# Cross-attention and MoE kernel: router weights folded into the values weights ahead of the first score, batches 1 and 2 of the values there too, ScalarE sending the first negated maxima, head sums one beat on

## The chip, the cores and the metric

The kernel runs on the 8 cores of one Trainium2 chip, as one program with different inputs for each core. No core sends anything to another. The metric is the device time of the slowest core in microseconds, as a median of executions. "Engines" are TensorE (PE, with its weight loads PEld), VectorE (DVE), ScalarE (ACT), GpSimd (POOL) and SyncE (SP, which here only issues DMAs).

## The reference

`x` has 4 batches of 512 rows of 128; `ctx_768` has 4 batches of 154 rows of 96. Two blocks follow each other, each one a cross-attention and a feed-forward part, all with residuals and layer norms:

```
x = x + xattn0(layernorm(x), ctx)    # 16 heads of 8, softmax over 154 keys
x = x + moe0(layernorm(x))           # 8 experts, top 1, capacity 256, order of all 2048 rows matters
x = x + xattn1(layernorm(x), ctx)    # 8 heads of 64
x = x + moe1(layernorm(x))           # 16 experts, top 4 in groups, and a shared expert
```

`moe0` admits a row to its expert only if fewer than 256 earlier rows (of all batches) chose the same expert. So every core has to know the choice of all 2048 rows, though it writes only 256 of them. A choice needs the first attention of its row, and then logits `(x + attention @ Wo + bo) @ wg` centred over the 128 features.

## The kernel before, in words

Each core computes the first attention for all four batches (its own batch is number 0 in its own order), takes from it the expert that each row chooses, and does everything else for its own 256 rows.

**Jobs, tiles and beats.** The first attention is cut into 8 jobs, two for each batch (8 heads each). A job has 8 tiles of maxima (`maximum`, L782: scores in float16, 128 rows by 616 key columns in two matmuls, of which DVE takes 4 maxima per tile, L1248) and 10 tiles of scores (`score`, L796: transposed, 128 key columns by 512 queries), whose exponentials ACT takes (`exp`, L533). The negated maxima enter the score matmul as extra rows of the stacked queries `qst` (`asked`), which needs a transpose on PE (`maxima_turn`, L834), a copy with sign on ACT (`negm`, L562) and a DMA into four partitions of `qst` (L360). Three `unit`s of a job (L811) multiply exponentials with values; ACT evacuates (L568), PE turns (L841), DVE divides by the row sums (`normalise`, L1259 and L1265) and adds heads (`heads_sum`, L1272).

The order is written out by hand: PE, ACT and DVE each go through the same loop of "beats" from -18 to 91, ten beats to a job, and tables of beats (L69 to L92) say which step stands in which beat. In a beat, PE does the score first, then the maxima, then the rest. Beats below 0 hold the work ahead of the first score. Every engine runs its list strictly in order; semaphores join the lists.

**The values.** `values_in(b, half)` (PE, L699 to L716) makes the values of a batch in 8 windows of 36 columns, 4 for each half, at float32 (two records for each matmul). Batch 0 uses plain weights (`wkv`). Batches 1 to 3 need only the chosen expert, so their weights `wvr` hold, for each head, `Wv Wo` times the router's weights, 8 numbers for the 8 experts. Making `wvr` is a chain of its own: PE `center @ wg` (L938), ACT copy to `wgc` (L554), PE `woT @ wgc` (L941), ACT copy to `wogc` (L557), DVE copy of `wkv` into `wvr` and product `blk` (L1324, L1325), PE `wvT @ blk` (L968), DVE copy into `wvr` (L1330). It is spread from beat -5 to beat 3, and the values of batches 1, 2 and 3 stand in beats 10 and 11, 20 and 21, 39 and 40. Their results go through ACT (`values_in`, L505) into `v0`, which POOL has cleared. Batches 2 and 3 use the PSUM bank `MISC`, which turns of maxima and layer-norm turns use as well.

**Queries.** Batches 1 to 3 get their queries from `queries(b)` (L723); ACT takes the high half (L493), the low half of batch 1 comes from a correcting matmul (L923) and ACT (L548), those of 2 and 3 from DVE (L1208). SP writes them to DRAM and reads them back stacked (L338, L345). SP's queue is in order as well: 4 loads of stacked keys (L364), the high queries of batch 1 (2 writes), the negated maxima of job 0 (L360), the low queries of batch 1.

**A filler matmul** on zeros (L668) stands before the first score, and others elsewhere.

## Time and profile before

| | |
|---|---|
| median of 3 runs | 157.21 us (156.16 to 157.5) |
| profiled execution, its own time | 157.14 us |
| span of its slowest core (core 0) | 155.3 us |
| spans of cores 0 to 7 | 155.3, 153.6, 154.8, 154.0, 155.0, 153.5, 154.2, 152.8 us |
| busy share of the span, core 0 | PE 91%, PEld 51%, DVE 70%, ACT 55%, POOL 22% |
| chain that ended last | PE 65%, DVE 14%, DMA 8%, SP's queue 4%, issue 4%, ACT 3% |

```profile
PE   6799885799989998999999999889999999999892
PEld 1643722443634643345453432223648689977791
DVE  4697799666676656697598887656657587364882
ACT  3348622476366666684576666877330579316920
PEclk9999999569999999999999999999999999999999
```

Each digit is one of 40 equal slices of the span (3.9 us), in tenths: how busy the engine was, and for PEclk which share of full speed TensorE's clock was granted (9 is 90% or more). A busy PE is not PE at its peak, as the ends of matmuls are modelled.

### The profile page before, as it was taken

The page shows a single profiled execution, that of the slowest core. Times are in us where ns is not written, and L with a number is a line of the kernel's source. Part 1 is how long each engine was busy: PE and PEld are TensorE (multiplying, and loading weights), DVE is VectorE, ACT ScalarE, POOL GpSimd, SP SyncE. Part 2 cuts the span into 40 slices and gives each one's busy share as a digit, 9 for nine tenths or more (in the row PEclk, how much of TensorE's full clock was granted, in tenths as well). Part 3 has the DMA queues.
Part 4 walks back from the last instruction along what each step waited for, and adds up shares of the span by engine and source line. Part 5 has one row for each costly group of instructions (what it writes and reads, how often), then busy time and mean ns, then how long its engine had stood idle before and what let it go on. Part 6 is the DMA issues. An engine that isn't in the chain of part 4 may idle for free.

```text
span 155.3 us, 2669 instructions; the slowest of 8 cores (152.8 to 155.3 us)
## 1 busy us (share of the span) xinstructions
PE 141.3 (91%) x909; PEld 79.4 (51%) x909; DVE 108.9 (70%) x315; ACT 85.0 (55%) x185; POOL 34.6 (22%) x42
## 2 busy tenths in 40 slices
PE   6799885799989998999999999889999999999892
PEld 1643722443634643345453432223648689977791
DVE  4697799666676656697598887656657587364882
ACT  3348622476366666684576666877330579316920
POOL 5539984954000850000100000000000300001000
PEclk9999999569999999999999999999999999999999
DMA  4851216310338348105008122000000000000001
GB/s 95 200 207 33 76 23 138 100 41 0 101 64 316 101 128 246 44 0 164 0 2 263 59 49 78 2 4 0 0 0 0 4 0 0 0 4 2 0 0 34
DMA packets 7552, 10.01 MB, mean 64 GB/s; under 512 B 2060, under 2 KB 6148, under 8 KB 7412
## 3 DMA queue, kind: packets, MB, share of 16 engines
q1 hardware_dynamic: 6980, 9.34, 21.0%
q10 hardware_dynamic: 560, 0.52, 1.3%
q8 instruction: 7, 0.11, 0.3%
q14 instruction: 5, 0.04, 0.1%
HBM read 8.12 MB, written 1.67 MB: 63 GB/s over the span
## 4 chain that ended last, share of the span: by engine, by line
PE 65%; DVE 14%; DMA 8%; SPq 4%; issue 4%; ACT 3%; POOL 1%; DVEq 0%; ACTq 0%
PE banks L811 13%; PE banks L796 10%; PE banks L782 6%; DVE mx L1248 5%; DMA k_parts<-kp 4%; PE banks L714 3%; PE banks L1131 3%; PE banks L1066 3%; PE banks L1040 3%; PE banks L1160 2%; DMA wkv<-w_kv 2%; SPq L364 2%; PE banks L841 2%; PE banks L668 2%; PE banks L675 2%
## 5 line engine op out<-in xcount | busy, mean ns | idle before, releaser
L1248 DVE TENSOR_REDUCE mx<-banks 128x4 f32<-128x616 f32 x64 | 49.1, 796 | 18.3 <-PE banks L782 18.1
L533 ACT ACTIVATE pt<-banks 128x512 f32<-128x512 f32 x80 | 45.7, 596 | 23.2 <-PE banks L796 22.8
L796 PE MATMUL banks<-asked,keys 128*128 128x512 f16 x80 | 31.8, 401 | 1.7 <-DMA asked<-negm 0.9
L782 PE MATMUL banks<-keys,asked 128*128 128x308 f16 x128 | 28.0, 303 | 2.6 <-DVE mx L1248 2.5
L811 PE MATMUL banks<-pt,v 128*32 128x512 f32 x192 | 25.6, 605 | 0.0
L782 PEld LDWEIGHTS banks<-keys,asked 128*128 128x128 f16 x128 | 12.0, 101 | 13.7 <-DVE mx L1248 5.2
L796 PEld LDWEIGHTS banks<-asked,keys 128*128 128x128 f16 x80 | 8.2, 105 | 20.9 <-ACT pt L533 10.9
L444 POOL TENSOR_TENSOR rstd<-ve,consts_f 128x2 f32<-128x2 f32 x3 | 2.2, 719 | 72.3 <-DVE ve L1196 56.0
L413 POOL TENSOR_SCALAR xn<-xs,mv,rstd 128x128 f32<-128x128 f32 x12 | 9.6, 814 | 0.3
L668 PE MATMUL banks<-zeros 128*128 128x512 bf16 x24 | 8.6, 506 | 1.2 <-DVE zeros L1211 1.2
L568 ACT ACTIVATE oT<-banks 128x512 f32<-128x512 f32 x8 | 4.8, 597 | 8.1 <-PE banks L811 8.1
L441 POOL TENSOR_SCALAR xr<-xr,w_first_s 128x2048 f32<-128x2048 f32 x1 | 5.4, 5446 | 14.2 <-DMA xr<-xT 14.2
L811 PEld LDWEIGHTS banks<-pt,v 128*32 128x32 f32 x192 | 3.8, 108 | 5.7 <-issue 4.5
L714 PEld LDWEIGHTS banks<-wvr,ctx_wide 112*128 112x128 f32 x48 | 5.9, 191 | 1.3 <-issue 0.6
L714 PE MATMUL banks<-wvr,ctx_wide 112*128 112x36 f32 x48 | 6.1, 272 | 0.4 <-DVE qp L1208 0.3
L1382 DVE TENSOR_TENSOR mxr<-banks,lnT 128x256 f32<-128x256 f32 x8 | 3.3, 422 | 2.9 <-PE banks L871 2.6
L405 POOL TENSOR_TENSOR rstd<-ve,consts_f 128x4 f32<-128x4 f32 x4 | 4.1, 1021 | 4.9 <-DVE ve L1196 4.8
L1259 DVE RECIPROCAL rec<-banks 128x32 f32<-128x32 f32 x8 | 2.8, 351 | 3.2 <-PE banks L841 3.2
L668 PEld LDWEIGHTS banks<-zeros 128*128 128x128 bf16 x24 | 2.8, 121 | 4.4 <-issue 2.2
L841 PE MATMUL banks<-consts_f,oT 128*128 128x128 f32 x32 | 4.9, 276 | 0.1
L1191 DVE BATCH_NORM_STATS2 st<-xs 128x6 f32<-128x128 f32 x20 | 4.4, 278 | 0.9 <-DMA xs<-x 0.8
L1005 PEld LDWEIGHTS banks<-w_late_s,mxr 128*128 128x128 f32 x32 | 4.0, 191 | 1.7 <-issue 1.7
...
## 6 DMA issues: line engine op xcount, KB each, us to landing
...
```

The lines of the kernel that those rows point to most:

```text
L413: g.tensor_scalar(xn[:, b, i, :], xs[:, t, :], mv[:, t, 0:1], rstd[:, t:t + 1], ALU.subtract, ALU.mult).then_inc(s["ln_xnp"], 1)
L441: g.tensor_scalar(xr[:], xr[:], bo0c, None, ALU.add).then_inc(s["xr_bias"], 1)
L533: a.activation(pt0[:, t % PT, :], ps[SCORES[t % 2]], ACT.Exp, scale=SCALE0).then_inc(s["a_exp"], 1)
L568: a.activation(oT[:, k % 2, :], ps[VALUES], ACT.Copy).then_inc(s["a_oT"], 1)
L668: mm(ps[bank], zeros[:, 0:P], zeros[:], start=True, stop=True)
L714: last = mm(ps[VALUES_BANK[b]][:, w * n:(w + 1) * n], ctx_wide[:, b, WINDOW_AT[w]:WINDOW_AT[w] + P], weights[:, WINDOWS[w][1]], start=True ...
L782: last = mm(ps[MAXIMA[t % 2] + r][:, 0:2 * NK], qst[:, b, g, i * P:(i + 1) * P], kst[:, key_at(b, g), r * 2 * NK:(r + 1) * 2 * NK], start= ...
L796: mm(ps[SCORES[t % 2]], kst[:, key_at(b, g), j * P:(j + 1) * P], qst[:, b, g, :], start=True, stop=True).then_inc(s["a_s"], 1)
L811: last = mm(ps[VALUES][c:c + VW, :], v0[:, k // 2, 2 * (k % 2) + g, 2 * ENTRY[j, z]:2 * ENTRY[j, z] + 2] .rearrange("p a w -> p (a w)"), p ...
L841: last = transpose(ps[VALUES][:, q * P:(q + 1) * P], oT[:, k % 2, q * P:(q + 1) * P], ident)
L1040: last = mm(ps[MAXIMA[n % 2] + r][:, 0:2 * NK], rows1[:, i * P:(i + 1) * P], folded[:, 2 * g + r], start=True, stop=True)
L1248: v.reduce_max(mx[:, k % 2, :, m % 2, m // 2].rearrange("p (r a) -> p r a", r=2), banks[:, at:at + 2, 0:2 * NK].rearrange("p r (a k) -> p ...
```

## The change

Four things move; no result is computed in another way.

1. The chain that makes `wvr` goes from beats -5 to 3 to beats -18 to -14. ACT makes the last copy into `wvr` in place of DVE; POOL does the copy of `wkv` and the product `blk` in place of DVE, and clears `v0`, `asked` and `k1` after them. `wvT @ blk` uses bank 1.
2. The values of batch 1 go from beats 10 and 11 to -6 and -5 (bank 5), those of batch 2 from 20 and 21 to 0 and 1. The turns of maxima of jobs 2 and 3 no longer wait for them; that of job 1 waits for batch 2's.
3. The turn and the negation of job 0's maxima go from beats -7 and -6 to -8, ahead of the queries of batch 1 (-9 to -7) and their low half (-7 to -6), and ACT issues the DMA itself. The score's first wait is on that DMA alone.
4. `heads_sum` stands after the maxima of the beat behind `normalise`, and for job 5 behind the core's own choice; the turn of the attended rows, the logits and their turns stand one beat later (`ATT_TURN` to `LOGIT_TURN`, `ROWS_LOGITS` to `ROWS_IN`), behind the unit of their beat.

```diff
--- before.py
+++ after.py
@@ -69,25 +69,26 @@
 MAX_AT = [-18, -17, -16, -14, -13, -12, -10, -9]
 THIRD_MAX_AT = [-15, -14, -13, -12, -11, -10, -9, -8]
 MAX_TURN, MAX_OUT = -7, -6
-
-VALUES_AT = {(0, 0): -17, (0, 1): -16, (1, 0): 10, (1, 1): 11, (2, 0): 20, (2, 1): 21, (3, 0): 39, (3, 1): 40}
-VALUES_IN = {0: -15, 1: 12, 2: 22, 3: 41}
-FOLD_HEADS, FOLD_VALUES, FOLD_IN = 0, 2, 3
-ROWS_LOGITS, ROWS_OUT, ROWS_TURN, ROWS_IN = 45, 46, 47, 48
-BASE_AT, ROUTE_AT = {49: 1, 55: 2, 75: 3}, {30: 0, 50: 1, 68: 2, 85: 3}
+FIRST_TURN = -8
+
+VALUES_AT = {(0, 0): -17, (0, 1): -16, (1, 0): -6, (1, 1): -5, (2, 0): 0, (2, 1): 1, (3, 0): 39, (3, 1): 40}
+VALUES_IN = {0: -15, 1: -4, 2: 2, 3: 41}
+ROWS_LOGITS, ROWS_OUT, ROWS_TURN, ROWS_IN = 46, 47, 48, 49
+BASE_AT, ROUTE_AT = {50: 1, 56: 2, 76: 3}, {31: 0, 51: 1, 68: 2, 85: 3}
+HEADS_SUM = {JT * k + 15: k for k in range(2, 7)} | {JT * 7 + 14: 7}
 STATS_AT = {-7: 2, 2: 3}
-DIRECT_LOW, LOW1, LOW1_OUT = 2, -7, -7
+DIRECT_LOW, LOW1, LOW1_OUT = 2, -6, -6
 SUBTRACT_AT, SUBTRACTED_AT = {2: -18, 3: -17}, {2: -17, 3: -16}
 TURN_AT, TURNED_AT = {-14: 1, 5: 2, 15: 3}, {-13: 1, 6: 2, 16: 3}
-QUERIES_AT, HIGH_AT, LOW_AT = {-9: 1, 7: 2, 17: 3}, {-8: 1, 8: 2, 18: 3}, {9: 2, 19: 3}
+QUERIES_AT, HIGH_AT, LOW_AT = {-7: 1, 7: 2, 17: 3}, {-7: 1, 8: 2, 18: 3}, {9: 2, 19: 3}
 QUERIES_BANK = (None, 1, 0, 0)
 DIRECT_BANK = (1, 5, 4, 0)
 KEYS_BANK = 7
-VALUES_BANK = (5, 0, 0, 0)
-ROUTER_IN, ROUTER_FOLD = -5, -3
+VALUES_BANK = (5, 5, 0, 0)
+ROUTER_IN, ROUTER_FOLD, VALUES_FOLD = -18, -17, -14
 UNIT_AT = [6, 9, 11]
 VAL_OUT, VAL_TURN, NORM = 11, 13, 14
-ATT_TURN, ATT_OUT, LOGIT, LOGIT_OUT, LOGIT_TURN, ROUTE = 15, 16, 17, 18, 19, 20
+ATT_TURN, ATT_OUT, LOGIT, LOGIT_OUT, LOGIT_TURN, ROUTE = 16, 17, 18, 19, 20, 20
 FIRST_BEAT, LAST_BEAT = MAX_AT[0], JT * (JOBS - 1) + ROUTE + 1
 
...
                 stack_keys(a)
-            write_queries(1, 0)
-            load_negated(0)
-            write_queries(1, 1)
-            stack_queries(1)
+            load_queries(1)
...
-            g.memset(keys[:, half_keys:].bitcast(U32), 0).then_inc(s["kst_zero"], 1)
+            g.memset(keys[:, half_keys:].bitcast(U32), 0).then_inc(s["filled"], 1)
+            g.memset(wgc[:, E0:], 0.0)
+            g.memset(wogc[:, E0:], 0.0)
             rows_scaled(1)
             pool.wait_ge(s["ln_xnp"], QT)
-            g.memset(v0[:, 1:].rearrange("p b g e w -> p (b g e w)").bitcast(U32), 0).then_inc(s["v0_zero_late"], 1)
-            pool.wait_ge(s["v0_zero_late"], 1)
-            g.memset(asked[KR:, NG0 * NQ // 2:].bitcast(U32), 0).then_inc(s["qst_zero_late"], 1)
-            pool.wait_ge(s["qst_zero_late"], 1)
-            g.memset(wgc[:], 0.0)
-            g.memset(wogc[:], 0.0)
-            g.memset(k1[:], 0.0).then_inc(s["k1_zero"], 1)
+            g.tensor_copy(wvr[:], wkv[:, D:]).then_inc(s["v_blk"], 1)
+            pool.wait_ge(s["ld_cf"], 16)
+            pool.wait_ge(s["wgc_in"], 2)
+            g.tensor_tensor(blk[:], wogc[:, 0:E0].unsqueeze(1).broadcast_to([P, H0, E0]),
+                            heads.unsqueeze(2).broadcast_to([P, H0, E0]), ALU.mult).then_inc(s["v_blk"], 1)
+            g.memset(v0[:, 1:].rearrange("p b g e w -> p (b g e w)").bitcast(U32), 0).then_inc(s["filled"], 1)
+            pool.wait_ge(s["filled"], 5)
+            g.memset(asked[KR:, NG0 * NQ // 2:].bitcast(U32), 0).then_inc(s["filled"], 1)
+            pool.wait_ge(s["filled"], 6)
             rows_scaled(2)
+            g.memset(k1[:], 0.0).then_inc(s["filled"], 1)
             pool.wait_ge(s["ln_xnp"], 2 * QT)
...
             direct_high(3)
+            act.wait_ge(s["wgc_ps"], 1)
+            a.activation(wgc[:, 0:E0], ps[1][:, 0:E0], ACT.Copy).then_inc(s["wgc_in"], 1)
 
...
+            def negated(k):
+                act.wait_ge(s["a_mT"], k + 1)
+                if k == 2:
+                    act.wait_ge(s["a_ng0"], 16)
+                if k > 2:
+                    act.wait_ge(s["a_ng_st"], 16 * (k - 2))
+                a.activation(negm[:, k % 2, :], ps[MISC][0:QT * 2 * GH, 0:P], ACT.Copy, scale=-1.0)\
+                    .then_inc(s["a_neg"], 1)
...
                     a.activation(wogc[:, 0:E0], ps[1][:, E0:2 * E0], ACT.Copy).then_inc(s["wgc_in"], 1)
-                if (k := job_at(beat, MAX_OUT)) is not None:
-                    act.wait_ge(s["a_mT"], k + 1)
-                    if k >= 2:
-                        act.wait_ge(s["a_ng_st"], 16 * (k - 1))
-                    a.activation(negm[:, k % 2, :], ps[MISC][0:QT * 2 * GH, 0:P], ACT.Copy, scale=-1.0)\
-                        .then_inc(s["a_neg"], 1)
+                if beat == VALUES_FOLD:
+                    act.wait_ge(s["v_blk"], 1)
+                    act.wait_ge(s["wogc_ps"], 2)
+                    a.activation(wvr[:].rearrange("c (a g w) -> c a g w", a=GH, w=VS)[:, :, :, 0:E0],
+                                 ps[1][0:CR, P:P + H0 * E0].rearrange("c (g a e) -> c a g e", g=NG0, e=E0), ACT.Copy)\
+                        .then_inc(s["v_rows"], 1)
+                if beat == FIRST_TURN:
+                    negated(0)
+                    act.wait_ge(s["a_neg"], 1)
+                    act.wait_ge(s["cleared"], 2)
+                    act.dma_start(qst[KR:KM, 0, 0:2, :].rearrange("a g (t n) -> a (g t) n", t=QT), negm[:, 0, :])\
+                        .then_inc(s["a_ng0"], 16)
+                if (k := job_at(beat, MAX_OUT)):
...
                 if half == 0:
                     if b == 0:
-                        pe.wait_ge(s["ctx_pad"], 1)
+                        pe.wait_ge(s["filled"], 2)
                         pe.wait_ge(s["qd_lo"], 2)
                     if b == 1:
                         pe.wait_ge(s["v_rows"], 1)
-                        pe.wait_ge(s["q0_lo"], 2)
+                        pe.wait_ge(s["v0_in"], 2)
                     if b == 2:
-                        pe.wait_ge(s["q0_lo"], 3)
+                        pe.wait_ge(s["a_neg"], 1)
                     if b == 3:
                         pe.wait_ge(s["r0"], 1)
                 n = NG0 * VS
...
-                if n == 0:
-                    pe.wait_ge(s["a_ng_st"], 16 * (k + 1))
+                if t == 0:
+                    pe.wait_ge(s["a_ng0"], 16)
+                elif n == 0:
+                    pe.wait_ge(s["a_ng_st"], 16 * k)
                 if t >= 2:
                     pe.wait_ge(s["a_exp"], t - 1)
-                else:
-                    pe.wait_ge(s["v0_in"], 2)
+                elif t == 1:
+                    pe.wait_ge(s["v0_in"], 4)
                 mm(ps[SCORES[t % 2]], kst[:, key_at(b, g), j * P:(j + 1) * P], qst[:, b, g, :],
...
+                if k == 1:
+                    pe.wait_ge(s["v0_in"], 6)
                 if k in (2, 3):
-                    pe.wait_ge(s["v0_in"], 2 * k)
+                    pe.wait_ge(s["q0_lo"], k)
                 if k == 4:
...
                     queries(QUERIES_AT[beat])
                 if beat == ROUTER_IN:
-
-                    pe.wait_ge(s["q0_lo"], 1)
+                    pe.wait_ge(s["qd_lo"], 1)
                     pe.wait_ge(s["ld_cf"], 16)
                     pe.wait_ge(s["ld_wf"], 16)
                     mm(ps[1][:, 0:E0], center, wg, start=True, stop=True).then_inc(s["wgc_ps"], 1)
                 if beat == ROUTER_FOLD:
                     pe.wait_ge(s["wgc_in"], 1)
                     mm(ps[1][:, E0:2 * E0], woT, wgc[:, 0:E0], start=True, stop=True).then_inc(s["wogc_ps"], 1)
-                if (k := job_at(beat, MAX_TURN)) is not None:
+                if beat == VALUES_FOLD:
+                    pe.wait_ge(s["v_blk"], 2)
+                    mm(ps[1][0:CR, P:P + H0 * E0], wvT, blk[:].rearrange("p h e -> p (h e)"), start=True, stop=True)\
+                        .then_inc(s["wogc_ps"], 1)
+                if beat == FIRST_TURN:
+                    maxima_turn(0)
+                if (k := job_at(beat, MAX_TURN)):
                     maxima_turn(k)
...
                 if (k := job_at(beat, NORM)) is not None:
                     normalise(k)
-                    if k > 1:
-                        heads_sum(k)
+                if HEADS_SUM.get(beat) == JOBS - 1:
+                    heads_sum(JOBS - 1)
                 if beat in BASE_AT:
                     rows_base(BASE_AT[beat])
                 if beat in ROUTE_AT:
                     first_choice(ROUTE_AT[beat])
-                if beat == FOLD_HEADS:
-                    dve.wait_ge(s["ld_cf"], 16)
-                    dve.wait_ge(s["wgc_in"], 2)
-                    v.tensor_copy(wvr[:], wkv[:, D:]).then_inc(s["v_blk"], 1)
-                    tt(blk[:], wogc[:, 0:E0].unsqueeze(1).broadcast_to([P, H0, E0]),
-                       heads.unsqueeze(2).broadcast_to([P, H0, E0]), ALU.mult).then_inc(s["v_blk"], 1)
-                if beat == FOLD_IN:
-                    dve.wait_ge(s["v_blk"], 1)
-                    dve.wait_ge(s["wogc_ps"], 2)
-                    v.tensor_copy(wvr[:].rearrange("c (a g w) -> c a g w", a=GH, w=VS)[:, :, :, 0:E0],
-                                  ps[VALUES][0:CR, 0:H0 * E0].rearrange("c (g a e) -> c a g e", g=NG0, e=E0))\
-                        .then_inc(s["v_rows"], 1)
                 for k, m in maxima_at(beat):
                     maximum(k, m)
+                if HEADS_SUM.get(beat, JOBS - 1) < JOBS - 1:
+                    heads_sum(HEADS_SUM[beat])```

**Where PE's steps stand now.** From beat -18 to -14 on PE, before the change (`L782` a tile of maxima, `L714` values of batch 0, `L695` the turn of the norm of batch 1):

```order
L782 MATMUL banks<-keys,asked 128x308 [waits qd_lo]
L782 MATMUL banks<-keys,asked 128x308
L919 MATMUL banks<-qh,minus 96x512 [waits qd_hi,minus]
L714 MATMUL banks<-wkv,ctx_wide 128x36 [waits qd_lo,ctx_pad]
L714 MATMUL banks<-wkv,ctx_wide 128x36 x3
L782 MATMUL banks<-keys,asked 128x308 [waits a_mx]
L782 MATMUL banks<-keys,asked 128x308
L714 MATMUL banks<-wkv,ctx_wide 128x36 x4
L782 MATMUL banks<-keys,asked 128x308 [waits a_mx]
L782 MATMUL banks<-keys,asked 128x308
L695 MATMUL banks<-consts_f,xn 128x128 [waits ln_xnp,qd_low2]
```

and the same stretch now, with the three matmuls of the fold (the numbers of the changed file: L955, L958, L961) between them:

```order
L955 MATMUL banks<-w_first_s,consts_f 128x8 [waits ld_wf,ld_cf,qd_lo]
L798 MATMUL banks<-keys,asked 128x308 [waits qd_lo]
L937 MATMUL banks<-qh,minus 96x512 [waits qd_hi,minus]
L730 MATMUL banks<-wkv,ctx_wide 128x36 [waits qd_lo,filled]
L730 MATMUL banks<-wkv,ctx_wide 128x36 x3
L958 MATMUL banks<-wgc,w_first_s 128x8 [waits wgc_in]
L798 MATMUL banks<-keys,asked 128x308 [waits a_mx]
L730 MATMUL banks<-wkv,ctx_wide 128x36 x4
L798 MATMUL banks<-keys,asked 128x308 [waits a_mx]
L711 MATMUL banks<-consts_f,xn 128x128 [waits ln_xnp,qd_low2]
L711 MATMUL banks<-consts_f,xn 128x128 [waits ln_xnp] x3
L961 MATMUL banks<-blk,w_first_s 112x128 [waits v_blk]
```

ACT's copy of the second product (`wogc`, L565) now stands between the two copies L481 for which L711 waits (`qd_low2`).

PE from beat -8 to the second score (beat 1), now:

```order
L852 MATMUL banks<-consts_f,mx 32x128 [waits ln_T0,a_mx]
L739 MATMUL banks<-lnT,w_first_s 128x512 [waits v_rows,ln_T0,ld_wf]
L941 MATMUL banks<-qp,minus 128x512 [waits q0_hi]
L730 MATMUL banks<-wvr,ctx_wide 128x36 [waits v0_in,v_rows]
L730 MATMUL banks<-wvr,ctx_wide 128x36 x7
L798 MATMUL banks<-keys,asked 128x308 [waits a_mx]
L684 MATMUL banks<-zeros 128x512 [waits qd_low2]
L814 MATMUL banks<-asked,keys 128x512 [waits a_ng0]
L730 MATMUL banks<-wvr,ctx_wide 128x36 [waits a_neg]
L730 MATMUL banks<-wvr,ctx_wide 128x36 x3
L814 MATMUL banks<-asked,keys 128x512 [waits v0_in]
L730 MATMUL banks<-wvr,ctx_wide 128x36 x4
```

The turn of the maxima (L852) now stands ahead of the queries (L739); between their correction (L941) and the filler (L684) stand 8 matmuls of values, then three tiles of maxima; 4 more stand behind each of the first two scores (L814).

DVE behind the normalisation of job 5 (beat 64), now:

```order
L1284 TENSOR_TENSOR ao<-banks,rec 128x4x64 [waits a_sum,a_rec]
L1375 TENSOR_REDUCE col<-lex 128x2 [waits b_ex]
L1384 MATCH_REPLACE own_pout<-top,own_pin 128x16
L1386 TENSOR_SCALAR mko<-own_pout 128x16 [waits v_chain]
L1387 SCALAR_TENSOR_TENSOR gated<-own_pout,gate 128x16
L1291 TENSOR_REDUCE sums<-ao 128x32 [waits a_nrm]
```

Before, the sum over heads (then L1272) stood directly behind the product `ao` (then L1265), ahead of the core's own choice.

## Rows read from the trace of the kernel before

**Rows 1.** Spans and clocks: core, us from first to last instruction, mean granted TensorE clock

```profile
core 0: 155.3 us, clock 0.978
```

**Rows 2.** Chain that ended last, core 0, 14 to 30 us: start, us, what

```profile
26.06 2.04 DMA asked<-negm
```

**Rows 3.** Timeline, DVE, core 0: start, us, engine, line, op, out<-in, count, [idle before <-releaser]

```profile
18.35 3.62 DVE L1248 TENSOR_REDUCE mx<-banks 128x4 f32<-128x616 f32 x5 [0.28 <-PE banks L782]
...
23.64 0.86 DVE L1191 BATCH_NORM_STATS2 st<-xs 128x6 f32<-128x128 f32 x4
...
25.03 2.91 DVE L1248 TENSOR_REDUCE mx<-banks 128x4 f32<-128x616 f32 x4
...
28.00 0.28 DVE L1325 TENSOR_TENSOR blk<-wogc,consts_f 128x128 f32<-128x128 f32 x1
```

**Rows 4.** Timeline, PE, core 0, ahead of the first score

```profile
18.15 0.60 PE L695 MATMUL banks<-consts_f,xn 128*128 128x128 f32 x4
...
20.90 1.02 PE L723 MATMUL banks<-lnT,w_first_s 128*128 128x512 f32 x2
...
26.86 0.39 PE L668 MATMUL banks<-zeros 128*128 128x512 bf16 x1
28.14 0.61 PE L796 MATMUL banks<-asked,keys 128*128 128x512 f16 x1 [0.89 <-DMA asked<-negm]
```

**Rows 5.** Timeline, ACT and POOL, core 0, to 30 us

```profile
15.51 1.35 ACT L480 ACTIVATE asked<-banks,w_first_s 96x512 f16<-96x512 f32 x2
...
23.71 0.25 ACT L562 ACTIVATE negm<-banks 32x128 f16<-32x128 f32 x1
...
29.73 0.60 ACT L533 ACTIVATE pt<-banks 128x512 f32<-128x512 f32 x1 [0.34 <-PE banks L796]
...
13.63 3.12 POOL L413 TENSOR_SCALAR xn<-xs,mv,rstd 128x128 f32<-128x128 f32 x4
```

**Rows 6.** Windows, core 0: stretch, us, busy (count) of PE, PEld, DVE, ACT, POOL, clock, DMA, GB/s

```profile
27.00:28.00 1.00, 0.25 (x2) 0.00 (x0) 1.00 (x4) 0.00 (x0) 1.00 (x3) 0.55 0.22 66
...
33.00:34.00 1.00, 1.00 (x7) 0.95 (x6) 0.66 (x1) 0.42 (x1) 0.90 (x2) 0.54 0.00 0
```

**Rows 7.** Core 3: windows as above, then its timeline on PE (scores 0 and 6)

```profile
30.00:32.00 2.00, 1.70 (x9) 0.80 (x7) 1.93 (x11) 1.64 (x4) 0.43 (x6) 0.84 0.53 161
...
27.74 0.61 PE L796 MATMUL banks<-asked,keys 128*128 128x512 f16 x1 [0.86 <-DMA asked<-negm]
...
32.74 0.38 PE L796 MATMUL banks<-asked,keys 128*128 128x512 f16 x1
```

**Rows 8.** Timeline, PE, core 0, beats 6, 10, 14, 20 and 24

```profile
33.94 0.38 PE L796 MATMUL banks<-asked,keys 128*128 128x512 f16 x1
...
38.91 0.39 PE L796 MATMUL banks<-asked,keys 128*128 128x512 f16 x1
...
45.50 0.38 PE L796 MATMUL banks<-asked,keys 128*128 128x512 f16 x1
...
51.91 0.39 PE L796 MATMUL banks<-asked,keys 128*128 128x512 f16 x1
...
57.42 0.38 PE L796 MATMUL banks<-asked,keys 128*128 128x512 f16 x1
```

**Rows 9.** Timeline, PE, core 0: half of batch 2's values, attended rows, logits

```profile
52.40 1.00 PE L714 MATMUL banks<-wvr,ctx_wide 112*128 112x36 f32 x8
53.23 0.39 PE L796 MATMUL banks<-asked,keys 128*128 128x512 f16 x1
...
58.73 0.63 PE L849 MATMUL banks<-consts_f,ao 128*128 128x128 f32 x4 [0.45 <-ACT negm L562]
...
79.72 0.86 PE L855 MATMUL banks<-xr,wgc 128*32 128x128 f32 x24 [0.35 <-ACT negm L562]
```

**Rows 10.** Timeline, DVE and PE, core 0, own choice

```profile
98.90 0.62 DVE L1272 TENSOR_REDUCE sums<-ao 128x32 f32<-128x256 f32 x1
...
101.40 0.27 PE L990 MATMUL banks<-consts_b,mko 128*8 128x128 bf16 x2 [0.77 <-DVE mko L1377]
```

More of the change, by code:

```diff
@@ L500, in values_in @@
                 else:
-                    act.wait_ge(s["v0_zero_late"], 1)
+                    act.wait_ge(s["filled"], 5)
                 win = ps[VALUES_BANK[b]][:, 0:len(WINDOWS) * NG0 * VS]\
@@ L550, in _ @@
                     exp(beat)
-                if beat == ROUTER_IN:
-                    act.wait_ge(s["k1_zero"], 1)
-                    act.wait_ge(s["wgc_ps"], 1)
-                    a.activation(wgc[:, 0:E0], ps[1][:, 0:E0], ACT.Copy).then_inc(s["wgc_in"], 1)
                 if beat == ROUTER_FOLD:
@@ L911, in _ @@
                             pe.wait_ge(s["kones_late"], 16)
[L912 removed]
+                            pe.wait_ge(s["filled"], 6)
                     maximum(k, m)
@@ L965, in _ @@
                     last.then_inc(s["a_lgT"], 1)
-                if beat == FOLD_VALUES:
-                    pe.wait_ge(s["v_blk"], 2)
-                    mm(ps[VALUES][0:CR, 0:H0 * E0], wvT, blk[:].rearrange("p h e -> p (h e)"), start=True, stop=True)\
-                        .then_inc(s["wogc_ps"], 1)
                 if beat == OWN_OUT:
@@ L1227, in _ @@
             dve.wait_ge(s["kd_lo"], 2)
-            dve.wait_ge(s["kst_zero"], 1)
+            dve.wait_ge(s["filled"], 1)
             for a in range(GH):
@@ L1301, in keys1_in @@
             def keys1_in():
-                dve.wait_ge(s["k1_zero"], 1)
+                dve.wait_ge(s["filled"], 7)
                 for n, bank in enumerate(K1_BANKS):
```

27 lines of the change are left out of this document (12 added, 15 removed).

## The prediction, made before the changed kernel ran

> **What bounds the kernel now.** I read the spans of the cores first: core 0 is the slowest, at 155.3 us [rows 1], and the sum below is made on it. The chain of waits comes next. Up to the first score it runs through SP's queue and a DMA: the negated maxima of job 0 land 2.04 us behind their start at 26.06 [rows 2]. ACT had made them at 23.96 [rows 5], so they stood 2.1 us in SP's queue. From the first score to the end of the loop the chain is mostly PE. The timelines say what else was near. DVE works without a gap from 18.35 to 27.9: the fourth to tenth maxima, statistics at 23.64, then four more [rows 3]. PE ends its filler at 27.25 and waits 0.89 for the DMA, so the first score starts at 28.14 [rows 4]. Last, the granted clock: on core 0 it drops to 0.5 within 27 to 28 and comes back within 33 to 34 [rows 6], about 6.8 us at the level of 1.2 GHz in place of 2.4. Core 3 leaves it in 30 to 32 [rows 7].
>
> **The start (beats -18 to 0).** The fold adds three short products on PE, and ACT's copy of the second now stands between the two copies L480 of [rows 5]. That product stands behind half of batch 0's values, so its copy ends near 17.35, the second L480 near 18.05 and not 16.86. PE's turn of batch 1 waits for it: 18.3 for 18.15 [rows 4]; the third product follows, and the fifth tile of maxima moves from 18.6 to 19.05. DVE is gapless behind that, so 0.45 stays. POOL's `blk` is no wait: POOL is free near 17.0 (four xn until 16.75 [rows 5], and 0.25 for two small memsets), and copy and product at one xn each (0.78) put it at 18.6, PE's demand at 18.8. DVE took 0.28 for `blk` [rows 3]. The Trainium skill's "GPSIMD Engine Reference", section 4.1, speaks against such a move: elementwise work with two inputs belongs on VectorE, about 2x slower on GpSimd. By that rule 0.28 becomes an estimated 0.56, below the bound I use; the sum stays the same either way.
>
> Then PE's new order counts. The turn of the maxima is at 22.45 and its DMA lands near 25.1, far ahead of need. The queries now start behind it at 23.0 (20.90 before), their high half takes ACT to 24.75 (0.69 each), the correction follows, and 16 matmuls of values (1.7 us or a little more: half a batch, 8 records, starts at 52.40 and the next operation at 53.23 [rows 9]) hold PE to 26.75. Only then come three tiles of maxima, and the third waits for a reduction of the first: 27.2 plus 0.75. The score starts at about 28.6. **Start: +0.45**, with bounds of -0.45 (PE's order costs nothing, only DVE's 27.7 binds) and +1.2 (`blk` 0.75 late).
>
> The DMA on ACT's own queue brings nothing in this sum. The Trainium skill's "DMA: Bandwidth & Descriptors", section "Issuing engines are not separate DMA queues", says that several issuing engines save only the time to initiate. The 2.1 us in SP's queue are such time; by the rule they are won, by the rows only 0.89 of them was ever waited for, and DVE and PE use that up. SP's queue itself gets shorter by one issue, so the queries of batch 1 are read back no later than now.
>
> **Scores 0 to 6.** They take 5.80 us now, from 28.14 to 33.94 [rows 4, 8], 5.00 on core 3 with less time at low clock [rows 7]. The new order takes out one product and puts in 16 matmuls; the turn of job 1's maxima waits for ACT's copy of them. At full clock I get 5.75: second score +1.35 (filler pair, values 0.88), third +0.9, ACT's copy of the values 0.5, then three exponentials at 0.6 [rows 5], the negation 0.25, the layer-norm turn 0.45. So 0. If the clock is low for about half of this, one group of 8 values records takes twice as long (+0.85) and the other matmuls 0.25 more: **+1.1**. If it is low throughout: both groups (+1.7) and what the low clock costs now (5.80 less a full-clock 4.5): +3.0. No row shows values at the low clock; I bound them by none and by double. I take the middle one: more PE work stands where core 0 had 1.35 and 0.89 us of idle, but it is narrow work (36 columns), and a gap of 0.7 us remains ahead of the correction.
>
> **Beats 10 to 14.** 6.59 us now (38.91 to 45.50) [rows 8]. Without batch 1's values, and without the turn's wait for them: 0.49 (score and a tile), 1.49 (and a unit), 0.75 (two tiles), then DVE's reduction of the first, which delays the next tile to +3.45, turn and values turn to +4.3. **-2.3**; bounds -1.2 (DVE and ACT take half back) and -2.5.
>
> **Beats 20 to 24.** 5.51 us now (51.91 to 57.42). The same count with one tile fewer is 3.5: **-2.0**, bounds -1.0 and -2.1. The 16 matmuls alone are 1.75 of it [rows 9].
>
> **One beat later.** The 0.45 and 0.35 us ahead of the attended rows' turn and the logits [rows 9] get a unit (1.0 us) as cover. ACT's exponential holds the next score a little, so I count **-0.55** for both (bounds 0 and -0.8).
>
> **The core's own choice.** PE waits 0.77 us for DVE, and the heads' sum of 0.62 stood ahead of it on DVE [rows 10]. It now stands behind: **-0.6** (bounds 0 and -0.62). The other five moved sums are neutral: DVE does the same work within the same beats.
>
> What is left of the program is unchanged. Reductions on DVE lose three small copies; SP's later queue has 5 us and more of lead over each demand.
>
> **Sum:** +0.45 +1.1 -2.3 -2.0 -0.55 -0.6 = -3.9 us. The profiled execution took 157.14 us with its span of 155.3, and the median of the runs is 157.21, the same within 0.1. So 157.1 - 3.9 = **153.2 us**. All cores do the same work, and core 0 stays slowest or near it.
>
> **Rivals.**
> - *The gap is filled, and the clock stays up* (or is low for a moment only). For it: PE gets 3.5 us more work around the first score. Against: the narrow matmuls. It saves the 1.1 and up to 0.5 of the start: 151.8 us. Chance 0.22.
> - *The clock stays low as long as now*, with all 8 values records of each half-batch of batch 2 in it. For it: core 0's clock fell with PE at work on both sides of its gaps. +1.9 over the forecast: 155.1 us. Chance 0.18.
> - *Pacing takes the values' time back:* in beats 10 to 24 DVE has a reduction of 0.73 in nearly each beat and two in beat 12; if scores wait for DVE and ACT, the lower bounds hold (1.1 + 1.0 less): 155.3 us. Chance 0.13.
> - *Slower:* the low clock begins ahead of the first score, near 24 where PE now waits for ACT, holds batch 1's values as well (+1.7 over the rival of the long low clock), and with `blk` late (+0.75) and half of the pacing loss (+1.0): 158.6 us. It decides once the low clock covers more than some 10 us, against 6.8 now. For it: the queries' chain through ACT is now late on PE. Chance 0.06.
> - *The change does nothing at its main place*: PE's removed matmuls were hidden. Against: [rows 8] are spaced by PE's work. It would be within 1%: 157 us. Chance 0.04.
>
> The forecast holds 0.37, from 152.4 to 154.4. One per cent (1.6 us) is about what a measurement tells from no change. Below 155.6 lie the forecast, the first rival, and about three quarters of the second and third: 0.37 + 0.22 + 0.14 + 0.09 = 0.82. Within 1%: 0.04 + 0.04 + 0.04, 0.12. Slower: 0.06. The range must reach both long-clock and pacing cases above and most of the first rival below: **151.3 to 156.0 us**.
>
> **What would show it.** The first score at 28.6 (27.7 to 29.4) on core 0, with nothing waited for at its DMA and PE held by values and a DVE reduction. The granted clock low for one stretch of 3 to 4 us. Beats 10 to 14 in 4.3 us and 20 to 24 in 3.5, with no values among them. No 0.77 ahead of the own choice's turn. A first score before 27.5 makes my start wrong; beats 10 to 14 above 5.3 us make the main term wrong; a low clock of 7 us with the predicted time would mean two errors that cancel.

## The result, and the profile after

The changed kernel takes **158.12 us** (median of 20 runs) against 157.05 for the kernel before (20 runs): a ratio of **1.0069**, 95% interval 1.0042 to 1.0097. The forecast of 153.2, with a range of 151.3 to 156.0, missed on the wrong side. The profiled execution took 157.81 us, with a span of 156.0 on core 2. The cores now lie up to 4.4 us apart (2.5 before), and differ by clock:

```profile
core 0: 154.6 us, clock 0.967
core 1: 151.6 us, clock 0.999
core 2: 156.0 us, clock 0.967
core 3: 155.5 us, clock 0.967
core 4: 151.9 us, clock 1.000
```

Windows say when. Columns: stretch, us, PE's busy time (instructions), granted clock, DMA share, GB/s; core 2 first, then core 1, which runs the same program.

```profile
25.00:27.00 2.00, 1.99 (x18) 1.00 0.44 110
27.00:29.00 2.00, 1.58 (x7) 0.56 0.47 126
29.00:37.00 8.00, 7.76 (x30) 0.50 0.16 50
...
29.00:37.00 8.00, 7.42 (x47) 1.00 0.18 50
```

Core 2 is at half clock for about 10.2 us (27.3 to 37.5), against 6.8 on core 0 before [rows 6]; core 1 not at all. So a core now has a span near 151.6, 153.2 or 155.4, with a mean clock of 0.997 to 1, 0.986 to 0.989, or 0.967: with no time at half clock, with some 3.4 us of it, or with 10.2. A few are lower still (0.943 to 0.957, spans of 156.3 to 159.3). In the runs that the comparison counts, 31 of 88 cores are at 0.967 or below; in the kernel before, none of 176 (81 at 0.985 to 0.989, 87 at 0.975 to 0.978). The time is that of the slowest of eight, and in every one of the 22 executions on record at least one core is at 0.967 or below. (The ratios, here and below, leave out executions in which one die (cores 0 to 3 or 4 to 7) is over 1% longer than the other at a lower clock, or which are over 1.5% above the fastest, here eleven of the 22 with the profiled one among them, of which I use single cores, whose spans and clocks are found in the counted runs too.)

Timeline of PE, core 2, from its wait for the query's high part past the first scores (start, us, engine, line, operation, count, [idle before <-releaser]):

```profile
25.01 0.39 PE L941 MATMUL banks<-qp,minus 128*128 128x512 f16 x1 [0.96 <-ACT qp L494]
25.24 1.87 PE L730 MATMUL banks<-wvr,ctx_wide 112*128 112x36 f32 x16
...
29.19 0.63 PE L814 MATMUL banks<-asked,keys 128*128 128x512 f16 x1 [0.22 <-issue]
29.61 0.72 PE L798 MATMUL banks<-keys,asked 128*128 128x308 f16 x2
30.13 1.76 PE L730 MATMUL banks<-wvr,ctx_wide 112*128 112x36 f32 x8
31.69 0.62 PE L814 MATMUL banks<-asked,keys 128*128 128x512 f16 x1
```

Eight narrow matmuls of values take 1.76 us; at full clock, on core 1, 0.98:

```profile
28.61 0.98 PE L730 MATMUL banks<-wvr,ctx_wide 112*128 112x36 f32 x8
```

Timeline of ACT, core 2: the transfer's issue, now on ACT, stands between the negation and the high part.

```profile
22.70 0.27 ACT L536 ACTIVATE negm<-banks 32x128 f16<-32x128 f32 x1 [2.74 <-PE banks L852]
23.00 1.23 ACTq L576 DMA_DIRECT2D asked<-negm  x1
24.27 0.69 ACT L494 ACTIVATE qp<-banks,w_first_s 128x512 f16<-128x512 f32 x1 [1.30 <-PE banks L739]
```

The scores' starts on PE are the ruler for the rest. Between two scores every core without a disturbance shows the same time to 0.02 us. Stretches in us (from the PE timelines; * on all eight cores):

| stretch | before, core 0 | after, core 2 (long half clock) | after, core 1 (full clock) | difference, core 2 less core 0 | forecast |
|---|---|---|---|---|---|
| score 0 starts | 28.14 | 29.19 | 28.11 | +1.05 | +0.45 |
| 0 to 6 | 5.80 | 8.50 | 5.56 | +2.70 | +1.1 |
| 6 to 10 | 4.97 | 4.97 | 4.97 | 0 | 0 |
| 10 to 14 | 6.59* | 4.43 | 4.43 | -2.16 | -2.3 |
| 14 to 20 | 6.41* | 6.79 | 6.41 | +0.38 | 0 |
| 20 to 24 | 5.51* | 3.57* | 3.57 | -1.94 | -2.0 |
| 24 to 66 | 41.51* | 42.76* | 42.76 | +1.25 | -0.55 |
| 66 to 68 | 2.67* | 2.01* | 2.02 | -0.66 | -0.6 |
| 68 to the end | | | | +0.07 | 0 |

The sum is +0.7, the distance of the two spans. Two rows carry the miss: 0 to 6, and 24 to 66. Waits of PE that are new in the second (core 2; the 0.45 and 0.35 us of [rows 9] are gone), and one of DVE:

```profile
62.15 0.43 PE L873 MATMUL banks<-xr,wgc 128*32 128x128 f32 x8 [0.43 <-ACT aoT L587]
...
81.13 1.06 PE L827 MATMUL banks<-pt,v 128*32 128x512 f32 x8 [0.34 <-DVE ao L1284]
84.25 0.55 PE L987 MATMUL banks<-consts_f,lgs 128*128 128x128 f32 x3 [0.33 <-ACT lgs L594]
...
85.89 0.19 DVE L1296 TENSOR_TENSOR base<-part,rows_lg 128x32 f32<-128x32 f32 x1 [0.90 <-ACT rows_lg L597]
```

### The profile page after: what moved, and what is told of

Read it like the earlier page. It is cut to its first block, busy times and chain, and to the rows that moved or that the text cites. A ratio compares the mean times of both kernels' runs of the same rounds, so it can differ in the third digit from the quotient of the medians.

```text
span 156.0 us, 2667 instructions; the slowest of 8 cores (151.6 to 156.0 us)
## 1 busy us (share of the span) xinstructions
PE 143.0 (92%) x907; PEld 81.2 (52%) x909; DVE 108.0 (69%) x312; ACT 84.8 (54%) x186; POOL 34.9 (22%) x44
## 4 chain that ended last, share of the span: by engine, by line
PE 72%; DVE 10%; DMA 6%; ACT 5%; issue 4%; ACTq 1%; DVEq 0%
PE banks L827 13%; PE banks L814 11%; PE banks L798 7%; PE banks L730 5%; DVE mx L1267 5%; DMA asked<-negm 4%; PE banks L684 3%; PE banks L1150 3%; PE banks L1085 3%; PE banks L1059 3%; PE banks L1179 2%; ACT pt L545 2%; PE banks L750 2%; DMA wkv<-w_kv 2%; PE banks L859 2%
## 5 line engine op out<-in xcount | busy, mean ns | idle before, releaser
L545 ACT ACTIVATE pt<-banks 128x512 f32<-128x512 f32 x80 | 45.2, 593 | 24.0 <-PE banks L814 23.8
L814 PE MATMUL banks<-asked,keys 128*128 128x512 f16 x80 | 31.6, 401 | 1.7 <-ACT pt L545 1.0
L798 PE MATMUL banks<-keys,asked 128*128 128x308 f16 x128 | 28.4, 308 | 2.5 <-DVE mx L1267 2.5
L827 PE MATMUL banks<-pt,v 128*32 128x512 f32 x192 | 25.6, 604 | 0.3 <-DVE ao L1284 0.3
L798 PEld LDWEIGHTS banks<-keys,asked 128*128 128x128 f16 x128 | 12.1, 102 | 14.1 <-DVE mx L1267 5.4
L814 PEld LDWEIGHTS banks<-asked,keys 128*128 128x128 f16 x80 | 8.3, 105 | 20.4 <-ACT pt L545 12.4
L684 PE MATMUL banks<-zeros 128*128 128x512 bf16 x22 | 8.0, 517 | 1.2 <-DVE zeros L1230 1.2
L730 PEld LDWEIGHTS banks<-wvr,ctx_wide 112*128 112x128 f32 x48 | 7.6, 239 | 0.7 <-DVE xs L1361 0.5
L730 PE MATMUL banks<-wvr,ctx_wide 112*128 112x36 f32 x48 | 7.5, 313 | 0.1
L827 PEld LDWEIGHTS banks<-pt,v 128*32 128x32 f32 x192 | 3.8, 108 | 6.2 <-issue 3.0
L684 PEld LDWEIGHTS banks<-zeros 128*128 128x128 bf16 x24 | 2.9, 124 | 4.4 <-issue 2.2
L1085 PE MATMUL banks<-v,pt 128*128 128x130 f32 (+1 forms) x40 | 4.8, 270 | 0.0
```

The source lines that it names most:

```text
L545: a.activation(pt0[:, t % PT, :], ps[SCORES[t % 2]], ACT.Exp, scale=SCALE0).then_inc(s["a_exp"], 1)
L684: mm(ps[bank], zeros[:, 0:P], zeros[:], start=True, stop=True)
L730: last = mm(ps[VALUES_BANK[b]][:, w * n:(w + 1) * n], ctx_wide[:, b, WINDOW_AT[w]:WINDOW_AT[w] + P], weights[:, WINDOWS[w][1]], start=True ...
L798: last = mm(ps[MAXIMA[t % 2] + r][:, 0:2 * NK], qst[:, b, g, i * P:(i + 1) * P], kst[:, key_at(b, g), r * 2 * NK:(r + 1) * 2 * NK], start= ...
L814: mm(ps[SCORES[t % 2]], kst[:, key_at(b, g), j * P:(j + 1) * P], qst[:, b, g, :], start=True, stop=True).then_inc(s["a_s"], 1)
L827: last = mm(ps[VALUES][c:c + VW, :], v0[:, k // 2, 2 * (k % 2) + g, 2 * ENTRY[j, z]:2 * ENTRY[j, z] + 2] .rearrange("p a w -> p (a w)"), p ...
```

## The experiments

My theory after the result: (a) the low clock catches the values' matmuls, now around the first scores, for up to 10.2 us; (b) the steps "one beat later" cost instead of gaining. Rivals: the late start and ACT's issue do it; the head sums do it; the moved values bring the waits in 24 to 66.

**fill.** The changed kernel with nine matmuls of zeros in PE's waits ahead of score 0 (into a bank that is free there):

```
+FILL = {-10: 2, -9: 1, -8: 1, -2: 1}
+                if beat in FILL:
+                    pe.wait_ge(s["qd_low2"], 1)
+                    stay_awake(SCORES[0], FILL[beat])
                 for k, m in maxima_at(beat):
 ...
                 if beat == LOW1:
+                    stay_awake(SCORES[0], 4)
                     pe.wait_ge(s["q0_hi"], 1)
```

> The changed kernel with nine more matmuls of zeros on PE, in its waits ahead of the first score (two and one and one ahead of the last maxima of job 0 and the first of job 1, four in the wait of L941 for the query's high part, one ahead of the last maximum before score 0). Theory: the low clock after the first score follows from PE's idle gaps at 20 to 28 us, and doubles the values' matmuls that now lie there. Then no core, or only single ones, shows the 10.2 us at half clock; scores 0 to 6 take 5.6 us on every core instead of up to 8.7, the fillers themselves cost under 0.3 us, and the slowest core's span falls from about 156 to 152 to 153.5: 154 to 155.5 us, a ratio to the kernel before of 0.98 to 0.99. Rival (the clock falls whatever PE does there, or the time lost is the late start and the late steps alone): the same cores stay at 0.967 and the time stays at 158.

Measured: 155.29 us, ratio 0.9896 (0.9862 to 0.993), 1.7% below the changed kernel. Scores 0 to 6 take 5.56 on all eight cores; of 56 counted cores none is at 0.967 or below, 53 at full clock. Core 1, scores 0 and 6:

```profile
28.56 0.38 PE L815 MATMUL banks<-asked,keys 128*128 128x512 f16 x1
...
34.12 0.38 PE L815 MATMUL banks<-asked,keys 128*128 128x512 f16 x1
```

Part (a) holds: from the turn of batch 1 to score 0 it takes as long as in the changed kernel at full clock (10.35 to 10.52 us, against 10.34 and 10.48 on cores 1 and 4), so the fillers changed next to nothing but the clock, and the spread of scores 0 to 6 was the clock's. What is left of the spread (spans of 150.5 to 153.1 us) lies in the loads (the turn of batch 1 starts at 16.57 to 18.21) and in scores 14 to 20 (6.41 to 7.36).

**before_fill.** The same on the kernel before (eleven zeros: one in each short wait, four ahead of the maxima that waited 1.35, three more behind its own filler at score 0):

```
+FILL = {-10: 1, -9: 1, -8: 1, -3: 4}
...
                 if beat == ROUTER_IN:
+                    stay_awake(SCORES[0], 1)
...
-AWAKE = {..., "first": 1, ...}
+AWAKE = {..., "first": 4, ...}
```

> The kernel before with eleven more matmuls of zeros in PE's waits ahead of score 0 (the waits of 0.27, 0.35, 1.35 and 0.89 us); nothing else. It prices the clock where no values lie behind the first scores: theory, scores 0 to 6 take 4.8 to 4.9 us on all cores instead of 5.0 to 5.8, and the time falls by 0.5 to 1.2 us, ratio 0.992 to 0.997, less than the 2.7 us that the same fillers gave the changed kernel. Rival (the clock gives the same to both, and the values' matmuls do not matter): ratio 0.983. If all cores stay at 0.978 the fillers do not hold the clock there.

Measured: 156.21 us, ratio 0.9951 (0.9916 to 0.9987); scores 0 to 6 take 4.3 to 4.8 us, with all cores of the profiled execution at 0.997 and more. Such fillers are worth 0.5% there and 1.7% in the changed kernel. Three things lie in the difference. The narrow matmuls of the values do not stand in the low clock there. The fillers themselves delay score 0 on some cores (up to 10.69 us from the turn of batch 1, at most 10.13 without them). And part of what the clock gives back is lost again, since PE then waits 0.57 to 1.08 us on all eight cores, as on none of the kernel before, until batch 1's query parts are read back. Timeline of PE, core 1:

```profile
31.66 0.44 PE L783 MATMUL banks<-keys,asked 128*128 128x308 f16 x2 [0.70 <-DMA asked<-q_parts]
```

So the 0.5% is not the clock's price alone, and how the difference splits among the three was not tried.

**values_back.** The values of batches 1 and 2 on their old beats, with the waits and banks that belong to them; the rest as changed:

```
-VALUES_AT = {..., (1, 0): -6, (1, 1): -5, (2, 0): 0, (2, 1): 1, ...}
+VALUES_AT = {..., (1, 0): 10, (1, 1): 11, (2, 0): 20, (2, 1): 21, ...}
```

> The changed kernel with the values of batches 1 and 2 back on beats 10, 11 and 20, 21; the fold of the router, ScalarE's negated maxima and the later steps stay. Theory: scores 0 to 6 fall back to 4.8 to 5.8 us although the clock is low as often as now, 10 to 14 and 20 to 24 take 6.6 and 5.5 us again instead of 4.4 and 3.6, and score 0 starts about 0.5 to 1 us earlier, since 1.9 us of matmuls leave the place ahead of it. Sum on a core with the long low stretch: -2.8 -0.8 +4.1, 158.6 us; on a core without it -0.8 +4.1 on 151.6, so that the cores lie within 2 us of each other. Rival (the values are innocent and the start is what is lost): scores 0 to 6 stay at 8.5 on the cores at 0.967, and the time is over 161.

Measured: 157.87 us, ratio 1.0065 (1.0035 to 1.0094). Scores 0 to 6 take 4.8 to 5.6 us, 10 to 14 and 20 to 24 are back at 6.59 and 5.51, and 24 to 66 stays at 42.76. From PE's turn of batch 1 to score 0 it takes 8.83 us on core 1 (10.34 in the changed kernel). My reckoning of the clock here was wrong: it is low less often (of 80 cores 2 are at 0.975 and none lower). In time, then, the whole move of the values, a gain of 4.1 us in beats 10 to 24, bought nothing: the later start (1.51 us) and the long half clock on some cores took it back.

This kernel has a loss of its own in place of those two. With the earlier start PE waits for the read back of the query parts, 0.95 to 1.54 us on all eight cores, and on cores 0 and 4 scores 6 to 10 take 5.90 and 6.53 us in place of 4.97. Core 4 is the slowest of the profiled execution. Timeline of PE, core 4:

```profile
32.10 0.44 PE L798 MATMUL banks<-keys,asked 128*128 128x308 f16 x2 [1.54 <-DMA asked<-q_parts]
```

So the equal times do not say that the values' move is worth nothing by itself.

**misc_back.** The steps "one beat later" undone, the head sums left:

```
-ROWS_LOGITS, ROWS_OUT, ROWS_TURN, ROWS_IN = 46, 47, 48, 49
+ROWS_LOGITS, ROWS_OUT, ROWS_TURN, ROWS_IN = 45, 46, 47, 48
-BASE_AT, ROUTE_AT = {50: 1, 56: 2, 76: 3}, {31: 0, 51: 1, 68: 2, 85: 3}
+BASE_AT, ROUTE_AT = {49: 1, 56: 2, 76: 3}, {30: 0, 50: 1, 68: 2, 85: 3}
-ATT_TURN, ATT_OUT, LOGIT, LOGIT_OUT, LOGIT_TURN, ROUTE = 16, 17, 18, 19, 20, 20
+ATT_TURN, ATT_OUT, LOGIT, LOGIT_OUT, LOGIT_TURN, ROUTE = 15, 16, 17, 18, 19, 20
```

> The changed kernel with the attended turn, its logits and their copy, and the rows' logits, copies and turn one beat earlier again, where the kernel before has them, and the routes of batches 0 and 1 and the base of batch 1 with them; the head sums stay one beat on. Theory (the late steps are what 24 to 66 lose): scores 24 to 66 take 41.5 to 41.7 us instead of 42.76 on all eight cores, the two waits of PE for ScalarE's negated maxima of 0.45 and 0.35 us are back, and base no longer waits 0.90 us for rows_lg; the time falls by 1.1 us, to 157. Rival (the head sums' move does it, since DVE sets the pace and each sum now stands behind a maximum): 24 to 66 stay at 42.3 to 42.8 and the time at 158.

Measured: 156.57 us, ratio 0.998 (0.9939 to 1.0021), and the ruler says it sharply: 24 to 66 takes 41.69 on all eight cores. Timeline of PE, core 2: the two waits of [rows 9] are back, and the time with them.

```profile
55.42 0.66 PE L867 MATMUL banks<-consts_f,ao 128*128 128x128 f32 x4 [0.60 <-DVE ao L1284]
...
76.45 0.86 PE L873 MATMUL banks<-xr,wgc 128*32 128x128 f32 x24 [0.35 <-ACT negm L536]
```

So these moves cost 1.07 us: by stretches +0.35 in 24 to 36 (attended turn and logits) and +0.67 in 36 to 50 (the rows' logits), the rest in 50 to 56. The remaining 0.18 stands in 24 to 30, where PE now waits 0.60 us for DVE's `ao` and not 0.45 for the negated maxima. It does not come with the head sums (`sums_only`, below); that it comes with the moved values, by which score 24 follows sooner, was not tried.

The bases of batches 2 and 3 stay one beat on with the head sums. Put back as well, to beats 55 and 75 (`late_back`), the kernel gave no time, as it stands still: DVE waits at the base of batch 2 for a sum that stands behind it in its own list.

**sums_only.** The kernel before with only the head sums one beat on (and the two bases that need them):

```
+HEADS_SUM = {JT * k + 15: k for k in range(2, 7)} | {JT * 7 + 14: 7}
-BASE_AT, ROUTE_AT = {49: 1, 55: 2, 75: 3}, {30: 0, 50: 1, 68: 2, 85: 3}
+BASE_AT, ROUTE_AT = {49: 1, 56: 2, 76: 3}, {30: 0, 50: 1, 68: 2, 85: 3}
...
                     normalise(k)
-                    if k > 1:
-                        heads_sum(k)
...
+                if HEADS_SUM.get(beat, JOBS - 1) < JOBS - 1:
+                    heads_sum(HEADS_SUM[beat])
```

> The kernel before with only the head sums one beat on (and the bases of batches 2 and 3, which need them, one beat on too). Theory: 24 to 66 stay at 41.5, scores 66 to 68 fall from 2.67 to 2.0 us as in the changed kernel (the own choice no longer stands behind a sum), and the time falls by 0.6 us: ratio 0.996. Rival (the sums' move costs what 24 to 66 lost): 24 to 66 rise by 0.5 to 1.2 us, and the ratio is 1.0 to 1.004.

Measured: 156.42 us, ratio 0.9952 (0.9924 to 0.9979); 24 to 66 41.51, 66 to 68 2.01. The part holds alone. Timeline of DVE, core 0: the mask `mko` is now made ahead of the sum, not behind it as in [rows 10].

```profile
98.70 0.17 DVE L1380 TENSOR_SCALAR mko<-own_pout 128x16 bf16<-128x16 f32 x1
98.87 0.61 DVE L1273 TENSOR_REDUCE sums<-ao 128x32 f32<-128x256 f32 x1
```

**sp_issue.** The changed kernel with the first negated maxima sent by SP again:

```
-                    act.dma_start(qst[KR:KM, 0, 0:2, :]..., negm[:, 0, :])
+            write_queries(1, 0)
+            sp.wait_ge(s["a_neg"], 1)
+            sp.dma_start(qst[KR:KM, 0, 0:2, :]..., negm[:, 0, :]).then_inc(s["a_ng0"], 16)
+            write_queries(1, 1)
```

> The changed kernel with the first negated maxima sent by SP, between the two writes of the query's parts as in the kernel before; the copy stays at its new place on ScalarE. Rival theory of the late start: ACT's 1.23 us for the issue delays the query's high part by as much, PE waits 0.96 us for it (L941), and score 0 starts 1 us late; then that wait goes, score 0 starts at 28.2 instead of 29.2 where the profile puts them side by side, the clock falls on fewer cores, and the time is 156.5 to 157.3. Theory of the clock: the gap of 0.96 us closes too, but the other gaps (0.19 to 0.48) stay, so the clock still falls on some cores and the gain is 0.3 to 1 us: 157.1 to 157.8. If the transfer is what score 0 waits for, it comes later by SP's two writes and the gain is nothing.

Measured: 158.3 us, ratio 1.006 (1.0014 to 1.0107), against 1.0069 for the changed kernel: no gain in time that can be told. The start did get earlier: turn of batch 1 to score 0 takes 10.04 us at full clock (core 1) instead of 10.34, PE's wait 0.52 instead of 0.83. But 13 of 48 counted cores are still at 0.967. And a wait that the changed kernel has too (scores 14 to 20 take up to 7.18 us there, 6.41 without it) is longest here: on core 5 score 20 waits 1.74 us for a transfer that SP issued at 48.55, right behind the 1 MB load of `xr` (SP's queue, then PE):

```profile
47.99 0.45 SPq L382 DMA_DIRECT2D xr<-xT  x1
48.55 0.69 SPq L359 DMA_DIRECT2D asked<-negm  x1
...
55.21 0.39 PE L816 MATMUL banks<-asked,keys 128*128 128x512 f16 x1 [1.74 <-DMA asked<-negm]
```

**fill_misc_back.** Fillers and late steps back together.

> The changed kernel with both: the nine matmuls of zeros in PE's waits ahead of the first score, and the late steps put back. Both parts are independent if the theory holds: scores 0 to 6 at 5.56 us and 24 to 66 at 41.5 on all cores, spans 149.3 to 152, and the time 154.1 us, 1.2 below the fillers alone (155.3): ratio 0.982. Rival: the earlier steps only move the waits (DVE is the bound there) and the ratio stays at 0.99.

Measured: 153.87 us, ratio 0.981 (0.9745 to 0.9876). Four runs. The two causes add up: 0.9% below the fillers alone, where misc_back alone stands 0.9% below the changed kernel. Scores 0 to 6 take 5.56 and 24 to 66 take 41.69 us on all eight cores.

**act_later, xr_early, both_later.** On top of that kernel: ACT's issue one step later, behind its copy of the high part, with two zeros fewer; SP's load of `xr` ahead of the query's parts; both.

```
+                if beat == FIRST_TURN + 1:
...
+                    act.dma_start(qst[KR:KM, 0, 0:2, :]..., negm[:, 0, :])
...
                 if beat == FIRST_TURN:
                     negated(0)
...
-                    act.dma_start(qst[KR:KM, 0, 0:2, :]..., negm[:, 0, :])
```

```
+                if k == 1:
+                    sp.dma_start(xr[:], xT).then_inc(s["ld_xr"], 16)
                 if 0 < k < B - 1:
                     load_queries(k + 1)
-                if k == 1:
-                    sp.dma_start(xr[:], xT).then_inc(s["ld_xr"], 16)
```

> The kernel with fillers and the late steps back (153.9 us), with ScalarE sending the first negated maxima one step later, behind its copy of the query's high part, and two fillers instead of four in PE's wait for that copy. Theory: ACT's 1.23 us for the issue stood in front of the high part, and PE's wait of 0.8 to 1.0 us at L941 came from that; from the turn of batch 1 (L711) to score 0 it takes 10.34 us at full clock now and 10.0 or less then, as with SP's issue (10.04), and the time falls by 0.3 us, to 153.6. Rival: the transfer then lands later than score 0 can start (a wait of score 0 for it of 0.3 to 1 us) and nothing or a loss comes out: 154 to 154.7.

> The kernel with fillers and the late steps back, with the load of xr (1 MB, 0.45 us of issue) on SP ahead of the query's parts of batch 2 instead of behind them. Theory: in the changed kernel score 20 comes 2.2 us sooner after score 10, and meets a transfer of negated maxima that is issued right behind this load (on core 5 of the run with SP's issue: issued at 48.55, score 20 waited until 55.21); with the load sent some 10 us sooner, scores 14 to 20 take 6.41 us on all cores instead of 6.41 to 7.06, and the slowest core gains 0.3 to 0.6 us: 153.3 to 153.6. Rival: the load then stands in the way of the query's parts, and scores 14 to 20, or 10 to 14, grow instead; 154 to 155.

> Both edits together. If both hold and are independent, 0.6 to 0.9 us below 153.9: 153.0 to 153.3, a ratio to the kernel before of 0.975 to 0.978. If an earlier start only meets score 20's wait, the time is that of the better of the two.

Measured: 153.51 us (0.978, 0.9708 to 0.9852), 154.22 us (0.9842, 0.9798 to 0.9886) and **153.2 us (0.9776, 0.9723 to 0.9828)**. On the ruler both hold: turn to score 0 takes 10.03 us instead of 10.34 with act_later, and scores 14 to 20 take 6.41 on all cores with xr_early (6.41 to 7.06 without it, 6.41 to 7.57 in act_later). The time of xr_early alone did not fall; its profiled slowest core began its turn of batch 1 at 19.66 where another began at 16.79, so in that execution the loads decided, not the wait that is gone. The intervals of all four kernels overlap (four runs each); only the ruler tells them apart. both_later is 2.2% below the kernel before (1.7 to 2.8%).

**fill_new_wait, fill_old_waits.** The changed kernel with only the four zeros at L941 (the gap that the change makes long), and with only the other five.

> The changed kernel with only the four matmuls of zeros in PE's wait for the query's high part (L941, 0.8 to 1.0 us), the one long gap that the change makes there. If that gap is what lets the clock fall for the long stretch, no core stays at 0.967 and the time is that of all nine fillers, 155.3 us (ratio 0.99). If the shorter gaps at 20 to 22 us and ahead of score 0 do it, as many cores as before stay at 0.967 (a third) and the time stays at 158.

> The changed kernel with only the other five matmuls of zeros, in the gaps of 0.2 to 0.6 us behind DVE's reductions, which the kernel before has as well; the gap of 0.8 to 1.0 us at L941 stays. If the new gap does it: a third of the cores at 0.967, 158 us. If the sum of all gaps does it, both halves help in part: some cores at 0.967, 156 to 157.5 us, in both runs.

Measured: 156.61 us (0.9914, 0.9878 to 0.995) and 156.87 us (0.9949, 0.9905 to 0.9993); each ratio rests on five of ten executions, with one core at 0.967 among their 80, so here the counts say more than the ratios. Of all 80 cores of each, 9 and 10 are at 0.967 or below, against 70 of 176 in the changed kernel; six of the 9 and four of the 10 stand in three executions of 162 to 175 us, so that 3 of 64 and 6 of 72 are left. Neither half does it alone, and each takes away most of the falls: no single one of the two groups of gaps is the cause.

## Why the prediction was wrong, point by point

- **The start** (+0.45, measured +1.05 on core 2). At full clock it was near. From ACT's copy of batch 0's queries (`qh`) to the turn of batch 1 it takes 6.10 us on all eight cores, against 5.90 before: the fold costs 0.20 there, where I had 0.15. From the turn to score 0 it takes 10.34 us against 9.99. What was left out is ACT's issue on ACT's own path; I counted the move of the transfer as free, and looked only at SP's queue. It is worth 0.3 us (10.34 to 10.03 in act_later). It took 1.09 us on core 1 and 1.23 on cores 2 and 4, whose PE waits 0.96 instead of the 0.7 that I saw; core 4, at full clock, needs 10.48. That is 0.14 more, and the half clock ahead of the score adds 0.42 (core 2 needs 10.90). The loads of core 2 came 0.07 sooner: 0.20 + 0.35 + 0.14 + 0.42 - 0.07 = 1.04. One reading was wrong: DVE was not without a gap up to 27.9 us, and of the 0.45 that I carried through it only 0.11 was left where its statistics start.

```profile
22.22 1.51 DVE L1248 TENSOR_REDUCE mx<-banks 128x4 f32<-128x616 f32 x2 [0.24 <-PE banks L782]
```

  (Timeline of DVE, core 0, before. `blk` took 0.41 us on POOL against 0.28 on DVE, and PE's product of it had no wait.)
- **Scores 0 to 6** (+1.1): mis-sized, and the main failure. The full-clock value was good (5.75 forecast, 5.56 measured), and so was the bound for a low clock throughout (+3.0, against +2.70 on core 2 and 8.50 to 8.69 us on the four cores at 0.967). I chose the middle, for a low clock over half of it. The argument for it was one core's clock; but the time is the slowest core's, and with eight draws the slowest core is the one that has the long stretch. The term should have been the bound, not the middle.
- **Beats 10 to 14 and 20 to 24** (-2.3, -2.0): -2.16 and -1.94, on every core. The pacing by DVE and ACT that could have taken half of it back did not come.
- **Beats 14 to 20** (nothing): +0.38 on core 2, up to 0.77 on another core. The beats before got shorter, and on some cores score 20 came before its transfer, which SP issues behind `xr`; with `xr` sent sooner no core waits. "5 us and more of lead" was read off the old spacing.
- **One beat later** (-0.55): this step had the wrong sign. It measured +1.07 for these moves. I read two waits of PE and covered them, and asked neither what the moved steps had covered at their old place nor who waits next for their results. From score 36 to 45 and from 49 to 50 the scores are spaced as before; the whole +0.67 stands in the four steps from 45 to 49. Before, the rows' logits (0.86 us of PE) ran while DVE made `ao`, and the unit behind them found it ready. Now the unit comes first and waits 0.34 for `ao`, the logits stand behind it, and their turn waits 0.33 for ACT's copy `lgs`. In 24 to 36 the logits wait 0.43 for ACT's copy `aoT`. DVE's base, which waited 0 before, now waits 0.90 for `rows_lg`, but that is no loss: DVE stands idle for PE another 0.62 us right behind it.
- **The own choice** (-0.6): -0.66, and alone in sums_only the same.
- **Rivals.** The slower one (0.06) was the nearest: low clock from ahead of the first score for some 10 us. It had the right point of decision; its surcharges for `blk` and pacing did not come, and the late steps took their place. With 31 of 88 cores at 0.967 or below, at least one of eight is there nearly every time (in all 22 executions), and 0.06 was far too little. The rival "the clock stays up" (151.8) is what core 1 shows: its span of 151.6 would be a time of 153.4, as the forecast reckons from span to time (+1.8), and 1.8 of that is the late steps (+1.25 for the -0.55 forecast). It holds for all eight cores at once in none of the 22 executions.

The measured terms, in the forecast's own manner: +1.05 +2.70 -2.16 +0.38 -1.94 +1.25 -0.66 +0.07 = +0.7 for the profiled spans; the medians differ by 1.1.

What stays open: why core 2 falls and core 4 does not, though both need 6.72 or 6.73 us from the turn of batch 1 to the correction L941 and wait the same 0.96 ahead of it. Which single gap matters was tried by halves only.
